# An eight-core transformer kernel: nine heads scored ahead, maxima turned before a group's second pair, last head weighed by tokens

### What is the reference?

```python
x = x + _L0_xattn_ref(_layernorm(x, axis=-1), ctx_1024, ctx_1024, ...)   # heads 0-15, causal
x = x + _L1_attn_ref(_layernorm(x, axis=-1), ...)                        # heads 16-31
x = x + _L1_xattn_ref(_layernorm(x, axis=-1), ctx_1024, ..., mask)       # heads 32-47, added mask
x = x + _L3_attn_ref(_layernorm(x, axis=-1), ...)                        # heads 48-63, alibi bias
# heads 64-79 and 80-95, two softmaxes over the same values
attn1 = jax.nn.softmax(jnp.einsum('bhqd,bhkd->bhqk', q1, k1) * SCALE, axis=-1)
attn2 = jax.nn.softmax(jnp.einsum('bhqd,bhkd->bhqk', q2, k2) * SCALE, axis=-1)
x = jnp.einsum('bhqk,bhkd->bhqd', attn1 - lambda_full * attn2, v1)
```

### What was edited?

The number of heads scored ahead goes from 7 to 9, except in the masked attention, which keeps 7. Outside the masked one, `turn_maxima` of the next group is called before the group's second pair and not behind it, the weighing of the second half of keys comes behind the second pair, and ScalarE copies the maxima rows one head earlier. In the last group of each attention the first three heads are weighed together (the third into two strips, one for each half of keys), and the fourth head is weighed directly by token: its exponentials are the weights and the 9 value columns are streamed into the token bank. A matmul with a constant matrix (the identity with two strips added) turns the other three and joins the third's halves. The exponentials of the last head are taken in two instructions. The two multiplications of a division become one over both tiles of queries, and the divisions of the 32-head part are two heads later.

```diff
@@ -108,7 +108,7 @@
 SLOTS_IN_LEAD = 4
 SCORE_BANKS, TURNED_BANKS = (0, 1, 4), (2, 3, 5)
-LEAD, WARM_LEAD = 7, 2
+LEAD, MASKED_LEAD, WARM_LEAD = 9, 7, 2
 DECAY_RATE, PREPARED, FIRST_CONSTANTS, CONSTANT_LOADS = 13, 26, 7, 10
@@ -303,6 +303,7 @@
         MASKED = KEEP.rearrange("p (a g) t -> p a (g t)", a=2)
         MASK_T = tile("turned_mask", 2 * T)
         ONES16 = K("ones").bitcast(BF16)
+        JOIN = tile("joining_columns", 96)
         PREP = arena(4600, 320)
         x_tiles = dram["x"].rearrange("(t p) d -> p t d", p=128)
         ctx_tiles = dram["ctx"].rearrange("(t p) d -> p t d", p=128)
@@ -373,6 +374,8 @@
         outputs_copied = nc.alloc_semaphore("outputs_copied")
         outputs_scaled = nc.alloc_semaphore("outputs_scaled")
         output_stored = nc.alloc_semaphore("output_stored")
+        joining_built = nc.alloc_semaphore("joining_built")
+        halves_raised = nc.alloc_semaphore("halves_raised")
         def load_table(function, i):
             nc.scalar.activation(table_scrap[:, i:i + 1], C("one"), function)
@@ -565,7 +568,7 @@
         def masked_by_tensor(n):
-            return place(n) < LEAD or place(n) in (9, 13)
+            return place(n) < MASKED_LEAD or place(n) in (9, 13)
         def wait_for_score_bank(pe, n, first):
             if n >= first + 3:
@@ -685,7 +688,8 @@
-            near, far = n + LEAD, n + LEAD + 1
+            lead = MASKED_LEAD if masked else LEAD
+            near, far = n + lead, n + lead + 1
             if masked:
                 for turned, ahead in ((n, near), (n + 1, far)):
                     wait_for_turned_bank(pe, turned, first)
@@ -767,37 +771,77 @@
             if kt == 1:
                 last.then_inc(heads_weighed, 1)
-        def weigh_last(pe, g, heads, causal):
+        def weigh_last_three(pe, g, causal):
             pe.wait_ge(heads_copied, g)
-            for j in heads:
-                n = PER_GROUP * g + j
-                pe.wait_ge(heads_raised, n + 1)
-                for kt in range(TT):
-                    first_query = 128 * kt if causal else 0
-                    last = nc.tensor.matmul(PS[32 * j:32 * j + 32, 6, first_query:T], VA[:, kt, n % HEADS, :],
-                                            PT[:, n % 8, T * kt + first_query:T * kt + T], start=(kt == 0), stop=(kt == 1),
-                                            skip_group_check=True)
-            if j == PER_GROUP - 1:
-                last.then_inc(heads_weighed, 1)
+            pe.wait_ge(heads_raised, PER_GROUP * g + 2)
+            for kt in range(TT):
+                first_query = 128 * kt if causal else 0
+                for j in range(2):
+                    n = PER_GROUP * g + j
+                    nc.tensor.matmul(PS[32 * j:32 * j + 32, 6, first_query:T], VA[:, kt, n % HEADS, :],
+                                     PT[:, n % 8, T * kt + first_query:T * kt + T], start=(kt == 0), stop=(kt == 1),
+                                     skip_group_check=True)
+            n = PER_GROUP * g + 2
+            pe.wait_ge(heads_raised, n + 1)
+            for kt in range(TT):
+                first_query = 128 * kt if causal else 0
+                last = nc.tensor.matmul(PS[64 + 32 * kt:96 + 32 * kt, 6, first_query:T], VA[:, kt, n % HEADS, :],
+                                        PT[:, n % 8, T * kt + first_query:T * kt + T], start=True, stop=True, skip_group_check=True)
+            last.then_inc(heads_weighed, 1)
+
+        def weigh_last_head(pe, n, causal):
+
+            g = n // PER_GROUP
+            pe.wait_ge(heads_bounded, n + 1)
+            for kt in range(TT):
+                if kt == 0:
+                    pe.wait_ge(halves_raised, attentions_up_to(n))
+                else:
+                    pe.wait_ge(heads_raised, n + 1)
+                for qt in range(kt if causal else 0, TT):
+                    nc.tensor.matmul(by_token(g)[:, 128 * qt + 96:128 * qt + 96 + HD + 1],
+                                     PT[:, n % 8, T * kt + 128 * qt:T * kt + 128 * qt + 128], VA[:, kt, n % HEADS, 0:HD + 1],
+                                     start=(kt == 0 and qt == 0), stop=(kt == (0 if causal and qt == 0 else 1)),
+                                     skip_group_check=True)
+
+        def attentions_up_to(n):
+            return 5 if n >= 64 else n // HEADS + 1
+
+        def is_last_head(n):
+            return n % HEADS == HEADS - 1 and n != 79
         def last_of_its_attention(g):
             return g % GROUPS == 3 and g != 19
+        def last_but_one(g):
+            return last_of_its_attention(g + 1)
+
         def by_token(g):
-            return PS[:, 1 if last_of_its_attention(g) else 7, T:2 * T]
+            return PS[:, 1 if last_of_its_attention(g) else 4 if last_but_one(g) else 7, T:2 * T]
         def turn_weighed(pe, g, last_turned):
             pe.wait_ge(heads_copied, g + 1)
-            pe.wait_ge(maxima_rows, last_turned + 1)
-            if last_of_its_attention(g):
-                pe.wait_ge(heads_bounded, PER_GROUP * (g + 1))
-            elif g >= 1:
-                pe.wait_ge(heads_divided, g)
+            if last_but_one(g):
+                pe.wait_ge(heads_bounded, PER_GROUP * (g + 2))
+            else:
+                pe.wait_ge(maxima_rows, last_turned + 1)
+                if g >= 1:
+                    pe.wait_ge(heads_divided, g)
             for qt in range(TT):
                 last = nc.tensor.transpose(by_token(g)[:, 128 * qt:128 * qt + 128],
                                            RAW[:, g % GROUPS, 128 * qt:128 * qt + 128], K("ident"))
+            last.then_inc(weighed_turned, 1)
+
+        def join_last_weighed(pe, g, causal):
+
+            pe.wait_ge(heads_copied, g + 1)
+            pe.wait_ge(joining_built, 2)
+            for qt in range(TT):
+                rows = slice(0, 96 if causal and qt == 0 else 128)
+                last = nc.tensor.matmul(by_token(g)[:, 128 * qt:128 * qt + 96], RAW[rows, g % GROUPS, 128 * qt:128 * qt + 128],
+                                        JOIN[rows, :], start=True, stop=True, skip_group_check=True)
             last.then_inc(weighed_turned, 1)
         def heads_on_tensor(pe, first, count, values, slot, slots, causal=False, alibi=False, masked=False):
@@ -807,7 +851,7 @@
             stack(pe, slot)
             slot += 1
             keep_warm(pe, 3 if masked else 0, 7)
-            for i in range(LEAD):
+            for i in range(MASKED_LEAD if masked else LEAD):
                 if i < 3:
                     wait_for_copies_out(pe, SCORE_BANKS[i], slot)
                 scores(pe, first + i, first, causal, alibi, masked, WARM_LEAD if i == 6 and slot == slots and not masked else 0)
@@ -816,10 +860,10 @@
                 if i in AFTER_SCORES and slot < slots:
                     stack(pe, slot)
                     slot += 1
-            for _ in range(2 if count > HEADS else 1):
-                if slot < slots:
-                    stack(pe, slot)
-                    slot += 1
+                if i == 7 or i == 6 and count > HEADS:
+                    if slot < slots:
+                        stack(pe, slot)
+                        slot += 1
             wait_for_copies_out(pe, TURNED_BANKS[0], slot)
             wait_for_copies_out(pe, TURNED_BANKS[1], slot)
             for j in range(groups):
@@ -829,26 +873,25 @@
                     while slot < slots:
                         stack(pe, slot)
                         slot += 1
+                if j < groups - 1 and not masked:
+                    turn_maxima(pe, group + j + 1)
                 if j == 1:
                     wait_for_copies_out(pe, 6, slot)
                 if j >= 1:
                     weigh(pe, group + j - 1, 0, causal)
-                if j == groups - 1:
+                pair(pe, first + 4 * j + 2, first, end, causal, alibi, masked)
+                if j < groups - 1 and masked:
+                    turn_maxima(pe, group + j + 1)
+                if j >= 1:
                     weigh(pe, group + j - 1, 1, causal)
-                pair(pe, first + 4 * j + 2, first, end, causal, alibi, masked)
-                if j < groups - 1:
-                    turn_maxima(pe, group + j + 1)
-                    if j >= 1:
-                        weigh(pe, group + j - 1, 1, causal)
-                    if j >= 2:
-                        turn_weighed(pe, group + j - 2, group + j + 1)
+                if j >= 2 and j < groups - 1:
+                    turn_weighed(pe, group + j - 2, group + j + 1)
             last = group + groups - 1
             turn_weighed(pe, last - 2, last)
-            weigh_last(pe, last, range(3), causal)
             turn_weighed(pe, last - 1, last)
-            weigh_last(pe, last, range(3, 4), causal)
-            keep_warm(pe, 1, 0)
-            turn_weighed(pe, last, last)
+            weigh_last_three(pe, last, causal)
+            weigh_last_head(pe, end - 1, causal)
+            join_last_weighed(pe, last, causal)
```

(33 more changed lines are left out.)

### What did one profiled run look like?

One profiled execution on the slowest core, in us unless ns is written; L12 is line 12 of the kernel. 1 busy time (PEld: TensorE's weight loads), 2 busy tenths in 40 slices (PEclk: granted clock), 3 DMA queues, 4 the chain that ended last, 5 costly groups with the idle time before them and its releaser, 6 DMA issues.

```text
span 383.6 us, 8505 instructions; the slowest of 8 cores (380.2 to 383.6 us)
## 1 busy us (share of the span) xinstructions
PE 344.1 (90%) x2770; PEld 238.8 (62%) x2770; DVE 172.4 (45%) x466; ACT 174.2 (45%) x396; POOL 35.1 (9%) x100
## 2 busy tenths in 40 slices
PE   1979989889999989999998889999999989988886
PEld 1757655667665467765686677877765567544465
DVE  1432573264448425772143323425266327777333
ACT  1475455264337623342565232226036534777342
POOL 0620100042110010000011000000010020001000
PEclk9989999999999999999899999789999999999999
DMA  6999960000000000000000000000000000000000
GB/s 158 331 304 205 355 214 2 0 3 0 0 2 3 3 0 2 2 3 0 2 1 2 1 2 0 2 0 3 1 2 2 2 0 3 3 2 2 3 0 15
DMA packets 4634, 15.63 MB, mean 41 GB/s; under 512 B 651, under 2 KB 2603, under 8 KB 3952
## 3 DMA queue, kind: packets, MB, share of 16 engines
q1 hardware_dynamic: 4592, 15.08, 13.5%
HBM read 14.95 MB, written 0.13 MB: 39 GB/s over the span
## 4 chain that ended last, share of the span: by engine, by line
PE 75%; DVE 9%; issue 7%; ACT 6%; DMA 1%; DVEq 0%; SPq 0%; ACTq 0%; POOL 0%; POOLq 0%
PE banks L383 10%; PE banks L470 8%; PE banks L654 4%; PE banks L764 4%; PE banks L564 3%; PE banks L778 3%; PE banks L799 2%; PE banks L395 2%; PE banks L388 2%; DVE maxima L945 2%; PE banks L647 2%; PE banks L1056 2%; PE banks L1109 2%; PE banks L1123 2%; PE banks L681 1%
## 5 line engine op out<-in xcount | busy, mean ns | idle before, releaser
L383 PE MATMUL banks<-constants 128*128 128x256 bf16 x541 | 74.9, 285 | 0.0
L383 PEld LDWEIGHTS banks<-constants 128*128 128x128 bf16 x541 | 55.1, 103 | 15.7 <-issue 3.3
L887 ACT ACTIVATE arena<-banks 128x512 f32<-128x512 f32 x80 | 44.8, 595 | 25.6 <-PE banks L681 21.9
L945 DVE TENSOR_REDUCE maxima<-banks 128x2 f32<-128x512 f32 x73 | 47.2, 688 | 16.4 <-PE banks L564 11.2
L564 PE MATMUL banks<-key_stacks,query_stacks 64*128 64x256 bf16 x192 | 34.5, 268 | 1.0 <-ACT query_stacks L533 0.7
L654 PE MATMUL banks<-query_stacks,key_stacks 64*128 64x256 bf16 x192 | 30.1, 266 | 4.2 <-DVE maxima L945 3.1
L654 PEld LDWEIGHTS banks<-query_stacks,key_stacks 64*128 64x128 bf16 x192 | 14.3, 94 | 17.4 <-issue 17.2
L764 PE MATMUL banks<-arena,values_and_ones 128*32 128x256 f32 (+1 forms) x304 | 22.6, 381 | 0.0
L391 ACT ACTIVATE squared_tokens<-banks 128x256 f32<-128x256 f32 x13 | 5.0, 384 | 38.0 <-PE banks L388 38.0
L470 PE MATMUL banks<-query_parts,query_selectors 128*128 128x256 bf16 x144 | 20.8, 276 | 1.2 <-DVE query_parts L443 0.6
L533 ACT ACTIVATE query_stacks<-banks 128x512 bf16<-128x512 f32 (+1 forms) x26 | 13.4, 530 | 16.6 <-PE banks L470 16.3
(11 more groups left out here) (543 smaller groups left out, 631.4 us busy)
## 6 DMA issues: line engine op xcount, KB each, us to landing
weights<-in_w SPq DMA_DIRECT2D x2, 1378.0 KB, 28.8
weights<-in_w SPq DMA_DIRECT2D x1, 1636.0 KB, 20.4
weights<-in_w SPq DMA_DIRECT2D x1, 1635.5 KB, 14.1
alibi_offsets<-in_offsets SPq DMA_DIRECT2D x2, 512.0 KB
weights<-in_w SPq DMA_DIRECT2D x1, 962.0 KB, 26.1
weights<-in_w SPq DMA_DIRECT2D x1, 961.5 KB, 24.1
key_selectors<-in_kselect SPq DMA_DIRECT2D x1, 768.0 KB, 8.8
query_selectors<-in_qselect SPq DMA_DIRECT2D x1, 768.0 KB, 8.8
```

Of the source, the lines that this page charges most:

```text
L383: nc.tensor.matmul(PS[:, bank, 0:T], ONES16[:, 0:128], ONES16[:, 0:T], start=True, stop=True)
L887: nc.scalar.activation(PT[:, n % 8, :], turned_bank(n), ACT.Exp, scale=scale).then_inc(heads_raised, 1)
L945: last = nc.vector.tensor_reduce(top, source.rearrange("p (q k) -> p q k", q=TT), AX.X, ALU.max)
```

### How fast was the old version?

| | before |
|---|---|
| median of 3 runs | 386.43 us |
| lowest run | 384.77 us |
| span of the profiled execution, slowest core | 383.6 us |
| PE / PEld busy | 344.1 us (90%) / 238.8 us (62%) |
| DVE / ACT / POOL busy | 172.4 us (45%) / 174.2 us (45%) / 35.1 us (9%) |
| chain that ended last | PE 75%, DVE 9%, issue 7%, ACT 6% |
| spans of the 8 cores | 380.2 to 383.6 us, granted clock 0.982 to 0.996 |

### What did the forecast say?

One thread of dependences through TensorE bounds the attentions, so its standing still counts: 4.5 (tails) + 2.4 + 0.6 (between groups) - 1.0 (start) = 6.5 us, 386.4 - 6.5 = 379.9 us, between 375.5 and 384.5 us.

### Faster or slower?

Change in run time: -1.5%.

The changed kernel took 379.81 us (median) against 385.6 us for the kernel before in the same comparison: ratio 0.9848, 95% interval 0.9813 to 0.9882, or by this ratio 5.9 us less. Forecast were 379.9 us and 6.5 us less. The gain is under 2%, and clear of the noise.

The account below looks back on a forecast made before the run.

Parts of the forecast that it names:

- The tail: End of each attention: fourth head's weighing beside the copy, less warming and division work; 0.9 us, five times, 4.5 us.
- The main idea of the tail: Each attention's tail: the fourth head's weighing nearly vanishes behind the copy, joining costs what the turning did; 0.75 us.
- the dropped warming matmul and the shorter division: Very end of each attention: one warming matmul and one division instruction less, about 0.15 us.
- Between the groups: TensorE's waits hidden by turning maxima a pair earlier: 2.4 us long part, 0.6 us 16-head attentions, less 1.0 us.
- The start: Attentions with the longer lead: first pair waits for seven bounded heads, not five; long part charged 1.0 us.
- the bound of 1.4 us: Start of attentions with the longer lead: most added before the first exponentials, a maximum taking 688 ns.
- The rival: Attentions' first half: VectorE's pace delays early turning, tail gains nothing; 5.6 us more, 392.0 us; slower by over 2%: 0.03.

### Why was the prediction right, and which of its terms were not?

The forecast time and direction were right, 379.9 us against 379.81 us, and the gain nearly so, 6.5 us against 5.9 us by the ratio. That the times met so closely is luck: two terms of the sum were off by nearly 2 us each and made up for one another, and the sum started from 386.4 us, where the kernel before took 385.6 us in the comparison.

**The tail: 0.9 us in each of five attentions, 4.5 us, was forecast; 2.5 to 2.8 us was measured.** This is the step that failed. With the tail put back alone the attentions lengthened by 2.7 us (142.90 to 145.62), and with the new tail alone they shortened by 2.5 us on core 7 and by 2.8 us on the other cores. What the prediction left out is another step of the same diff: in the last group of every attention, the masked one too, the second half of keys of the group before is weighed behind the last pair, where before the change it was weighed ahead of it. (In the other groups it stood behind the pair already.) VectorE's copy of that result (0.42 us), which used to run beside the pair, then stands in the open, since the next heads use the same bank. The trace has five new waits of 0.5 us for it, and the turnings come in two bursts. With this one weighing back ahead of the pair the kernel took 373.47 us, and the attentions were 4.2 us shorter (138.67), 0.77 to 0.89 us each. So without the moved weighing the new tail gains 7.0 us on the old one (145.62 to 138.67), more than forecast, and the moved weighing takes 4.2 us of them back.

**The main idea of the tail worked as forecast.** The forecast put the fourth head's weighing beside ScalarE's copy of the other three and took 0.75 us a tail for it. Chain of waits (start us, us, what), tail of the masked attention, core 7, of the changed kernel with the old tail:

```profile
176.94 0.37 PE banks L803 x2
177.31 1.33 PE banks L782 x12
178.64 0.37 PE banks L803 x2
179.01 0.99 PE banks L782 x4
...
180.14 0.39 ACT arena L903
...
180.88 0.41 PE banks L803 x2
```

The same with the new tail and the weighing back ahead of the pair:

```profile
173.07 0.59 PE banks L833 x4
173.66 0.34 PE banks L782 x2
...
174.65 0.99 PE banks L803 x8
175.63 0.52 PE banks L843 x4
```

From the end of the fourth head's weighing to the end of the last turning it was 1.29 us (180.00 to 181.29); now only the joining stands there, 0.52 us. That is 0.77 us. The prediction did not count what the other three heads gave: their weighing takes 0.99 us (173.66 to 174.65) and not 1.33 us, and the two turnings ahead of it 0.59 us and not 0.74 us, together 0.49 us. The stretch from there to the projection, where the dropped warming matmul and the shorter division were to give 0.15 us, is 0.06 us shorter. This makes 1.33 us with a rest of 0.01 us; the moved weighing takes 0.89 us of it, and 0.44 us is left.

**The fourth head's weighing got no shorter.** By token it takes 0.99 us, as in the old form. Its four matmuls stream 9 columns each and are as long as their weight loads: TensorE records eight loads for them, 0.97 us. The Trainium skill, "TensorE: Matmul & The Clock Gate", section "LDWEIGHTS (loading the stationary operand)", puts a load in ns at the number of columns over 1.2, so an estimate by that page is 107 ns for 128 columns. Here the eight loads come to 121 ns each of the 0.97 us, near to it, though a single record, which overlaps its neighbours, lasts 192 ns.

**The long attention gained most.** With the new tail alone each 16-head attention was 0.2 to 0.5 us shorter, the long one 1.4 us. The diff also turns the last group but one of each attention into another bank (4 and not 7), so that this turning no longer waits for the division of the group before. In the kernel before that wait was 0.6 us, in the long attention only, and it is gone from the changed one. That it accounts for the difference is likely and was not tried alone.

**Between the groups: 2.0 us net was forecast (2.4 in the long part, 0.6 in the others, less 1.0 at the start); 3.7 us was measured.** That is the kernel with the old tail and the rest of the change against the kernel before, 145.62 against 149.31 us. The long attention gave 2.3 us where 1.4 us was forecast, the 16-head ones 1.4 us where 0.6 us was. The term was read off two single places of the chain, of which the 0.50 us in the long attention was no wait for a maximum but the gap between GpSimd's split and the turning. TensorE's waits for maxima, splits and rows came to 6.4 us before and 0.9 us after (core 5). The period of the later groups of the long attention fell from 4.0 us to between 3.4 and 3.5 us, because these waits went together; what is left of it is 3.33 to 3.40 us of TensorE work.

**The start was right in kind.** The first exponentials come 0.45 to 0.95 us later after the first score in the four attentions with the longer lead, under the bound of 1.4 us.

**The rival, that VectorE's pace holds up the early turning, is real and is what the longer lead prevents.** With the early turning and only seven heads ahead the kernel took 396.98 us, 11.4 us more than before; TensorE waited 19.8 us for GpSimd's splits of the maxima (15.1 us) and for divisions (4.7 us). Nine heads ahead without the early turning took 383.47 us, no better than the 381.96 us of the kernel before with the new tail alone. Neither half of this pair pays by itself.

**The main cause of the measured gain** is thus the pair of nine heads ahead and early turning, with the rows copied a head earlier (3.7 us of 6.4 us in the attentions), then the new tail less what the moved weighing took back (7.0 less 4.2, 2.7 us by the unrounded sums).

What stays open: the merged multiplication, the later divisions and the earlier copying of the rows were not tried alone. And the kernel with the weighing back ahead of the pair is about 6 us faster than the changed one by the ratios, of which the attentions explain 4.2 us; the rest of the program, which is the same, differs by about 3 us from one profiled execution to another on the same core. One part of it shows: the stretch between the masked and the alibi attention took 100.2 to 101.1 us on six of the eight cores of the changed kernel, and 99.4 us on seven with the weighing put back, at mean granted clocks of 0.98 and 1.00 on core 7. Whether the clock differs because of the edit is not shown.

### What carries over to other kernels?

When a diff moves several steps, cost each move by itself: a step that is "only" put behind another can bring a copy into the open and eat more than half of what the rest of the tail earns (4.2 of 7.0 us here). Starting a dependent chain earlier pays only if its inputs are early too; issued in order on the busiest engine, a wait that comes too soon blocks everything behind it. Read a pipelined stage by its period against the busy time of its busiest engine, since one or two waits picked from a chain understate what goes when all of them go.

### What was not expected of the hardware?

A float32 matmul with 128x128 weights and 9 streamed columns costs its weight loads: eight matmul records in 0.99 us, eight weight loads in 0.97 us. As two records of each stand for one matmul of the program, one costs 0.25 us. Eight records with a single streamed column, right behind them in the changed kernel's trace (L1528), have weight loads of 0.97 us as well.

One VectorE multiplication over 128x64 took 225 ns, against 186 ns for one over 128x32: most of such an instruction doesn't depend on its size.

The stretch without attentions between the masked and the alibi one took 102.3 us on core 5 and 99.5 us on core 7 of the same execution of the kernel before, with a mean granted clock of 0.95 and 0.98 in windows over it, so part of it ran at 1.2 GHz and not at 2.4 GHz, on core 5 for longer. Such differences are half as large as the whole gain, which is why the attentions were timed by themselves.
